# Selective scan, two layernorms and a ternary FFN: scratch tensors in load order, a new slot plan and past values taken directly

**Profile.** One profiled execution on the slowest core, in us unless ns is written; L12 is line 12 of the kernel. 1 busy time (PEld: TensorE's weight loads), 2 busy tenths in 40 slices (PEclk: granted clock), 3 DMA queues, 4 the chain that ended last, 5 costly groups with the idle time before them and its releaser, 6 DMA issues. The chain is left out here.

```text
span 906.9 us, 19671 instructions
## 1 busy us (share of the span) xinstructions
PE 724.2 (80%) x7202; PEld 616.5 (68%) x7202; DVE 762.5 (84%) x984; ACT 606.0 (67%) x1204; POOL 677.8 (75%) x651
## 2 busy tenths in 40 slices
PE   3357788797888879788887979798796979878885
PEld 1146677676777767677767767687776868777773
DVE  6149898989989898998989899898989889889981
ACT  3547486677758666875867687677767767676623
POOL 0038977787878778787878788787878878788980
PEclk8559999999999999999999999999999999999996
DMA  2796959595876949678784957778594877769100
GB/s 72 115 213 92 218 117 182 164 173 159 177 171 115 230 107 170 175 156 186 115 229 105 168 168 168 180 134 213 102 209 120 168 180 177 173 107 207 55 24 24
DMA packets 189061, 136.49 MB, mean 150 GB/s; under 512 B 85218, under 2 KB 168484, under 8 KB 188964
## 3 DMA queue, kind: packets, MB, share of 16 engines
q1 hardware_dynamic: 188964, 135.23, 68.7%
HBM read 111.59 MB, written 23.59 MB: 149 GB/s over the span
## 5 line engine op out<-in xcount | busy, mean ns | idle before, releaser
L410 POOL TENSOR_TENSOR states<-states,c_all 128x1024 f32<-128x1024 f32 x256 | 605.2, 2364 | 36.7
L689 DVE TENSOR_TENSOR_SCAN states<-decay,dbx 128x1024 f32<-128x1024 f32 x256 | 585.1, 2286 | 32.2 <-PE y L889 21.6
L861 PE MATMUL dbx<-b_diag,u_stack 128*128 128x64 bf16 x4096 | 282.5, 251 | 78.9 <-DVE states L689 57.7
L861 PEld LDWEIGHTS dbx<-b_diag,u_stack 128*128 128x128 bf16 x4096 | 251.9, 125 | 122.4 <-DVE states L689 65.6
L436 ACT ACTIVATE decay<-dtt,a_neg 128x508 f32<-128x508 f32 x512 | 333.9, 712 | 0.0
L889 PE MATMUL y<-ident,states 128*128 128x128 f32 x2048 | 277.4, 280 | 3.4 <-POOL states L410 3.4
L889 PEld LDWEIGHTS y<-ident,states 128*128 128x128 f32 x2048 | 241.2, 146 | 19.1 <-issue 8.9
L375 POOL TENSOR_TENSOR past<-a_first,states 128x8 f32<-128x8 f32 x192 | 41.6, 216 | 98.6 <-DVE states L689 97.7
L1002 PE MATMUL misc<-w_ffn,e_t 128*128 128x256 f32 x256 | 75.7, 420 | 0.0
L677 DVE TENSOR_TENSOR dbx<-dbx,past 128x8 f32<-128x8 f32 x256 | 40.8, 159 | 35.2 <-PE dbx L861 24.3
L514 ACT ACTIVATE a_first<-a_first 128x64 f32<-128x64 f32 x32 | 8.4, 263 | 88.4 <-POOL a_first L384 88.4
(11 more groups left out here) (73 smaller groups left out, 615.0 us busy)
## 6 DMA issues: line engine op xcount, KB each, us to landing
c_all<-c_scr SPq DMA_DIRECT2D x128, 512.0 KB, 7.6
u_stack<-u_scr SPq DMA_DIRECT2D x256, 128.0 KB, 5.2
u_scr<-u_parts SPq DMA_DIRECT2D x32, 384.0 KB, 6.0
xt<-in_x_t SPq DMA_DIRECT2D x16, 512.0 KB, 8.1
out_y<-xs SPq DMA_DIRECT2D x32, 256.0 KB, 4.5
b_diag<-b_scr SPq DMA_DIRECT2D x256, 8.0 KB
b_scr<-b_parts SPq DMA_DIRECT2D x16, 128.0 KB, 2.5
c_scr<-proj SPq DMA_DIRECT2D x16, 32.0 KB, 7.4
```

Source lines behind the costliest of these rows:

```text
L410: nc.gpsimd.tensor_tensor(h[:], h[:], c_all[:, g // H, ls], ALU.mult).then_inc(S["prod_ok"], 1)
L689: nc.vector.tensor_tensor_scan(out=states[r][:].rearrange("p g l -> p (g l)"), data0=decay[g][:, ls].rearrange("p g l -> p (g l)"), data1= ...
L861: last = nc.tensor.matmul(dbx[r][:, b, :, k * BL:(k + 1) * BL].rearrange("p g l -> p l g"), u_stack[c.par][:, blk, h * P:(h + 1) * P], b_d ...
```

**Old kernel.**

- three timed runs: 908.80, 909.73, 909.87 us
- profiled execution: its time, its span: 908.73 us, 906.9 us
- busy of the span: VectorE 84%, TensorE 80% (weight loads 68%), GpSimd 75%, ScalarE 67%
- scan, VectorE L689: 256 of 2286 ns, 585.1 us
- add of the past value, VectorE L677: 256 of 159 ns, 40.8 us
- product with C, GpSimd L410: 256 of 2364 ns, 605.2 us
- dbx matmuls, TensorE L861: 4096, 282.5 us
- dbx matmuls of one unit: a group of 16 takes 1.06 to 1.07 us in the timeline
- start of the first scan, of the last dbx matmul: 49.58 us, 875.7 us
- DMA: 136.49 MB in 189061 packets, 85218 of them under 512 bytes

**Reference program.**

```python
proj = x @ x_proj_w.T + x_proj_b                  # x: (4, 2048, 256)
dt_r, Bm, C = split(proj, [64, 16, 16])
dt = softplus(dt_r @ dt_proj_w.T + dt_proj_b)
dA = exp(dt[..., None] * A)                       # A = -exp(A_log): (256, 16)
dBX = (dt * x)[..., None] * Bm[:, :, None, :]
h[l] = dA[l] * h[l-1] + dBX[l]                    # along the sequence
y = einsum('bldn,bln->bld', h, C)
x = layernorm(x + y)
w = ternary_quantize(ffn_weight) * alpha
out = layernorm(x + x @ w.T + ffn_bias)
```

**Patch.**

- u_scr and b_scr get the order in which they are loaded: position in a block of 16, then block, part by part. The SBUF tiles u_parts, b_parts and b_diag have their dimensions reordered to match; the block index of the matmuls follows (u_blk, b_blk). A half chunk of u is saved in 3 DMAs (before: 1) and loaded in 3 (before: 8; copies of a part now come from one broadcast source). B is still loaded in 16 DMAs.
- GpSimd computes the past value of the unit two slots on only where one exists inside the chunk. At a chunk's end it writes the product straight into carry, and the copy to carry is gone; VectorE reads carry for the first unit of a stream. Where a sequence opens there is no add (16 of 256 units), and the scan waits for the matmuls alone.
- VectorE adds the past value right behind each scan, before all other pieces. The pairs of BATCH_NORM_STATS are spread over two slots; relu_plus no longer waits for w_t, less_rounded does, a slot later.
- The projection is done one slot before the chunk's slots and in slot 0 (EARLY 1, before 2), most of prep moves one or so slots later, the second half of post on TensorE one earlier; c_save moves from slot 15 to slot 1.
- Chunk indices are plain numbers (the unused register form is removed).

```diff
-EARLY = 2
+EARLY = 1
+STATS = {4: (0, 0, 0), 5: (0, 0, 1), 8: (0, 1, 0), 9: (0, 1, 1), 11: (1, 0, 0), 12: (1, 0, 1), 14: (1, 1, 0), 15: (1, 1, 1)}
...
-        u_parts = [sb(f"u_parts{q}", [P, QT, 3, D], BF16) for q in range(2)]
-        b_parts = sb("b_parts", [P, LT, PAIRS, N], BF16)
+        u_parts = [sb(f"u_parts{q}", [P, PARTS, QT, D], BF16) for q in range(2)]
+        b_parts = sb("b_parts", [P, PAIRS, LT, N], BF16)
-        b_diag = [sb(f"b_diag{k}", [P, NBL, BL, N], BF16) for k in range(2)]
+        b_diag = [sb(f"b_diag{k}", [P, BL, NBL, N], BF16) for k in range(2)]
...
             def b_load(c, part):
-                src = b_scr[rows(c)].rearrange("(k l) c n -> l c k n", l=BL)
                 for l in range(part * BL // 2, (part + 1) * BL // 2):
-                    sp.dma_start(b_diag[c.par][l:P:BL, :, l, :], src[l]).then_inc(S["b_in"], 16)
+                    sp.dma_start(b_diag[c.par][l:P:BL, l, :, :].rearrange("p b n -> p (b n)"),
+                                 b_scr[c.off, l].rearrange("k (c e) -> c k e", c=PAIRS)).then_inc(S["b_in"], 16)
...
             def u_load(c, q):
-                for p in range(PAIRS):
-                    sp.dma_start(u_stack[c.par][p * BL:(p + 1) * BL, q * (NBL // 2):(q + 1) * (NBL // 2), :],
-                                 src[UPART[p]]).then_inc(u_in[q], 16)
+                sp.wait_ge(u_out[q], c.times(16 * PARTS, 16 * PARTS))
+                for part in range(PARTS):
+                    p0, p1 = UPART.index(part), UPART.index(part) + UPART.count(part)
+                    src = u_scr[2 * c.off + q, part].rearrange("l k e -> l (k e)")
+                    sp.dma_start(u_stack[c.par][p0 * BL:p1 * BL, q * (NBL // 2):(q + 1) * (NBL // 2), :]
+                                 .rearrange("p b d -> p (b d)"),
+                                 src.unsqueeze(0).to_broadcast([p1 - p0, BL, NBL // 2 * D])).then_inc(u_in[q], 16)
...
-                    if ls == NLS - 1:
-                        nc.gpsimd.tensor_copy(carry[:, g, :], h[:, :, LS - 1]).then_inc(S["carry_ok"], 1)
...
             def scan(i, s):
-                    dve.wait_ge(S["first_ok"], n + 1)
+                    if has_past(c, ls):
+                        dve.wait_ge(S["first_ok"], ADDED[n + 1])
+                    else:
+                        dve.wait_ge(S["dbx_ok"], n + 1)
...
             def relu_plus(c, q):
                 dve.wait_ge(S["exp_z"], c.times(2, q + 1))
-                dve.wait_ge(S["w_z"], c.times(2, q + 1))
...
             def slot(i, s):
                 scan(i, s)
+                if at(i, s) is not None and walk(i, s, 1) is not None:
+                    add_past(*walk(i, s, 1))
                 for place in range(2):
-                    if place == 1 and at(i, s) is not None and walk(i, s, 1) is not None:
-                        add_past(*walk(i, s, 1))
...
             def fill(i, s):
-                    blk = ls * (LS // BL) + k
+                    u_blk = ls // QT * (NBL // 2) + k * QT + ls % QT
+                    b_blk = k * LT + ls
-                                                u_stack[c.par][:, blk, h * P:(h + 1) * P],
-                                                b_diag[c.par][:, blk, :, n0:n0 + GB],
+                                                u_stack[c.par][:, u_blk, h * P:(h + 1) * P],
+                                                b_diag[c.par][:, :, b_blk, n0:n0 + GB],
```

More of the change, by code:

```diff
@@ L65, with __init__ @@
 LATE = (1, 3)
+STATS = {4: (0, 0, 0), 5: (0, 0, 1), 8: (0, 1, 0), 9: (0, 1, 1), 11: (1, 0, 0), 12: (1, 0, 1), 14: (1, 1, 0), 15: (1, 1, 1)}
 LAST_SLOT = [6, 11, 14, UPC + 3]
 class Chunk:
-    def __init__(self, reg, off):
-        self.reg, self.off = reg, off
+    def __init__(self, off):
+        self.off = off
         self.par = off % 2
@@ L77, in __add__ @@
     def __add__(self, d):
-        return Chunk(self.reg, self.off + d)
+        return Chunk(self.off + d)
     def times(self, k, add=0):
-        if self.reg is None:
-            return k * self.off + add
-        return self.reg * (PERIOD * k) + (k * self.off + add)
+        return k * self.off + add
     def exists(self):
[L87 to L107, removed]
+        return 0 <= self.off < NCH
 def at(ch, s):
@@ L116, in at, with unit, ring, has_past @@
     return (ch, g, ls) if ch.exists() else None
-def walk(ch, s, d):
[L121 to L126, removed]
+PLACES = [(c, s) for c in range(NCH + 1) for s in range(UPC) if at(Chunk(c), s) is not None]
+NUMBER = {p: n for n, p in enumerate(PLACES)}
+UNITS = [at(Chunk(c), s) for c, s in PLACES]
+INNER = list(accumulate([0] + [ls > 0 for c, g, ls in UNITS]))
+ADDED = list(accumulate([0] + [ls > 0 or not c.opens for c, g, ls in UNITS]))
+def unit(ch, s):
+    return NUMBER[ch.off + s // UPC, s % UPC]
+def ring(ch, s, n):
+    return unit(ch, s) % n
+def has_past(c, ls):
+    return ls > 0 or not c.opens
+def crossings(c, g):
+    return STREAMS * (c.off - c.off // CPB - 1) + g + 1
+def walk(ch, s, d):
+    n = unit(ch, s) + d
+    return (Chunk(PLACES[n][0]), PLACES[n][1]) if 0 <= n < len(PLACES) else None
 def selective_scan_ternary_kernel(nc, x, x_t, xproj_t, xproj_b, dtw_t, dt_b, a_log, ffn_t, alpha, ffn_b,
@@ L207, in load_xt @@
             def load_xt(c):
-                if c.reg is not None or c.off >= 2:
+                if c.off >= 2:
                     sp.wait_ge(S["x_ps"], c.times(1, -1))
@@ L225, in b_save @@
                 sp.wait_ge(S["b3_ok"], c.times(1, 1))
-                sp.dma_start(b_scr[rows(c)].rearrange("(t p) c n -> p t c n", p=P), b_parts[:]).then_inc(S["b_out"], 16)
+                sp.dma_start(b_scr[c.off].rearrange("l k e -> k l e"),
+                             b_parts[:].rearrange("p c t n -> p (c t n)")).then_inc(S["b_out"], 16)
             def b_load(c, part):
@@ L231, in b_load @@
                     sp.wait_ge(S["b_out"], c.times(16, 16))
[L232 removed]
                 for l in range(part * BL // 2, (part + 1) * BL // 2):
[L234 removed]
+                    sp.dma_start(b_diag[c.par][l:P:BL, l, :, :].rearrange("p b n -> p (b n)"),
+                                 b_scr[c.off, l].rearrange("k (c e) -> c k e", c=PAIRS)).then_inc(S["b_in"], 16)
             def u_save(c, q):
[L237 removed]
                 sp.wait_ge(S["u3_ok"], c.times(2, q + 1))
[L239 to L240 removed]
+                for part in range(PARTS):
+                    sp.dma_start(u_scr[2 * c.off + q, part].rearrange("l k e -> k l e"),
+                                 u_parts[q][:, part].rearrange("p t d -> p (t d)")).then_inc(u_out[q], 16)
             def u_load(c, q):
[L244 to L249 removed]
+                sp.wait_ge(u_out[q], c.times(16 * PARTS, 16 * PARTS))
+                for part in range(PARTS):
+                    p0, p1 = UPART.index(part), UPART.index(part) + UPART.count(part)
[3 more added lines that the diff above has]
+                                 src.unsqueeze(0).to_broadcast([p1 - p0, BL, NBL // 2 * D])).then_inc(u_in[q], 16)
             def store(c, q):
@@ L260, in slot @@
                     c_load(i, 1, 1, unit(prev, 15) + 1 if prev.exists() else None)
+                if s == 1 and nxt.exists():
+                    c_save(nxt)
                 if s == 2 and (i + -2).exists():
@@ L286, in slot @@
                     c_load(nxt, 0, 3, unit(i, 11) + 1)
-                if s == 14 and (i + -1).exists():
-                    store(i + -1, 0)
-                if s == 12 and nxt.exists():
                     u_load(nxt, 1)
-                if s == 15 and two.exists():
-                    c_save(two)
+                if s == 14 and prev.exists():
+                    store(prev, 0)
                 if s == 15 and nxt.exists():
                     c_load(nxt, 1, 0, unit(i, 13) + 1)
-            first = Chunk(None, 0)
+            first = Chunk(0)
             load_xt(first)
@@ L334, in _ @@
                 for s in range(UPC):
-                    slot(Chunk(None, i), s)
+                    slot(Chunk(i), s)
             sp.wait_ge(S["stored"], 16 * 2 * NCH)
@@ L356, in take_past @@
             def take_past(i, s):
[L358 to L361, removed]
+                c, g, ls = at(i, s)
                 h, ng = g % H, g // H
[L363 to L376, removed]
+                end = states[ring(i, s, 4)][:, :, LS - 1]
+                if ls < NLS - 1:
+                    pool.wait_ge(S["afirst_ok"], c.times(2, 1 + (ls + 1) // QT))
+                    nc.gpsimd.tensor_tensor(past[:, ring(i, s + 2, 2), :], a_first[c.par][:, h, ng * G:(ng + 1) * G, ls + 1], end,
+                                            ALU.mult).then_inc(S["past_ok"], 1)
+                    pool.wait_ge(S["past_ok"], INNER[unit(i, s + 2) + 1])
+                elif (c + 1).exists() and not (c + 1).opens:
+                    pool.wait_ge(S["afirst_ok"], (c + 1).times(2, 1))
+                    nc.gpsimd.tensor_tensor(carry[:, g, :], a_first[(c + 1).par][:, h, ng * G:(ng + 1) * G, 0], end,
```

(103 more changed lines are left out.)

127 lines of the change are left out of this document (62 added, 65 removed).

**Effect.** Run time went up by 32.6%.

The changed kernel takes 1205.38 us against 909.26 us: the ratio is 1.3263, with a 95% interval of 1.3204 to 1.3322. It is a third slower. Both are medians of four timings.

The account below looks back on a forecast made before the run. The prediction took VectorE to bound the steady state and one queue the start. Its sum was 909.7 - 25 - 2.5 - 7 = 875 us, forecast as 879 with a little held back for new collisions, range 860 to 902 us.

Parts of the forecast that it names:

- the loads were priced by their issue: Queue at the start: three loads of u at 1.4 us each instead of eight in about 3.75 us, 2.4 us won per half.
- the steady share of 0.75: DMA engines in the steady state: their share of 0.75 falls, but nobody waits for it there.
- 25 of VectorE's waits: VectorE in the steady state: 25 us won of 49.4 us of waits, some of the rest coming back elsewhere.
- 2.5 of adds left out: VectorE where a sequence opens: 16 adds left out, 159 ns each, give 2.5 us.
- 7 at the start: Start, bound by one queue: shorter issue of u and B and faster landings, less two more saves per half, win 7 us.
- The three waits that the change aimed at: VectorE: the stats wait for FFN matmuls (26.2 us) mostly goes, w_t (14.0) goes, past (9.2) shrinks.
- the wait for y: VectorE in the steady state: this wait of 20.1 us was left standing.
- the two more saves: Queue at the start: two more saves per half, taken off the gain from shorter issue and landings.
- The rival that was named: TensorE reading b_diag at 1 KB stride: a unit's matmuls take 1.6 us, not 1.07; time near 925 us; slower 0.08.

**Why the prediction was wrong.**

The forecast was 879 us, within 860 to 902, and so somewhat faster than before. The changed kernel took 1205.38 us, against 909.26 before.

**The main cause.** The changed kernel is slow because each half chunk of u is loaded by three DMAs whose outermost dimension is the number of copies, 3 or 2. In stretches of them in which every compute engine is idle, the DMA share is 0.19 to 0.20, about 3 of 16 engines, at up to 27 GB/s for each. At the start the data are used 20.9 us after the first load is issued, where it was 10.6 us before, and TensorE waits 325.6 us for u in the whole run, where it waited 20.3. With eight loads of 16 partitions in their place, and nothing else altered, the kernel took 877.32 us where it took 1205.38. The three loads (with the new order of u and its three saves) put into the kernel before brought it from 910.16 to 1268.74 us; with eight loads in their place it took 911.00. And the changed kernel with eight loads without broadcast, but with 4 as the outermost dimension of the source, took 1021.73 us, at a share of 0.21 to 0.24 while the first half of u was loaded.

The Trainium skill, "DMA: Bandwidth & Descriptors", section "Why a DMA increments its semaphore by 16 and not by 1", states that the number of engines is the largest up to 16 that divides the slowest dimension of both access patterns, and that it is the lowest-numbered ones. By that rule 48 partitions against 3 copies give 3, 32 against 2 give 2, and 16 against 4 give 4, on overlapping engines. The traces agree in such idle stretches, with a mean share of 0.19 to 0.20 for the three loads together and 0.21 to 0.24 for the source of 4 groups; 0.13 just before a half lands fits the 2, but other transfers were under way there. Its section "Rules for kernel authors" names a leading broadcast as the case to avoid.

**Step that failed: the loads were priced by their issue.** The prediction counted 1.4 us for three loads against 3.75 for eight and called it a gain of 2.4 us for each half. The issue did get shorter, 2.22 us for 3.77. But a load's price is its issue and its landing, and the landing was taken to get shorter with longer pieces. From the first issue to the first matmul that uses the half it went from 10.6 to 20.9 us. The diff shows what had to be asked about: a source of [3, 16, 4096], with the copies in front.

**Step that failed: the DMA share.** The prediction said that the steady share of 0.75 falls and that nobody waits for it. It fell to 0.40, and all engines waited in the end for DMAs. The share is a mean over 16 engines: 0.19 with every compute engine idle is not spare capacity, it is about three engines at work and the others with nothing to do.

**The rest of the sum, tested with eight loads.** The prediction counted 34.5 us as won: 25 of VectorE's waits, 2.5 of adds left out, 7 at the start. The changed kernel with eight loads took 877.32 us, 32.8 less than the kernel before beside it. That is close, but by luck and not by these terms. The waits of VectorE from 100 to 840 us in that run:

```profile
DVE states L678 <- PE y L880: 47.6, 68, 1.4
DVE states L678 <- ACT decay L416: 11.7, 28, 0.6
DVE dbx L663 <- PE dbx L852: 1.1, 1, 1.1
```

The three waits that the change aimed at, 49.4 us before (26.2 for the FFN matmuls that feed the stats, 14.0 for w_t, 9.2 for the past value), are gone entirely. But the wait for y, which the prediction left standing at 20.1 us, rose to 47.6, and one for decay of 11.7 is new: 69.5 us of named waits became 59.3. The prediction had foreseen that some would come back elsewhere, and counted 25 us as kept; 39 of the 49 came back and 10 were kept. VectorE as a whole gained 34.3 us of span, half by idle time (144.4 to 127.3 us) and half by busy time (762.5 to 745.3). The second half was foreseen only as 2.5 us of adds left out. The adds gave 3.6 (40.8 to 29.8 + 7.4), and the 64 tiny shift instructions fell from 20.3 to 12.2 us. Before, about half of them stood right behind a scan and took 0.43 to 0.46 us there, and those behind an add 0.15 to 0.16:

```profile
402.56 0.15 DVE L677 TENSOR_TENSOR dbx<-dbx,past 128x8 f32<-128x8 f32 x1
402.62 0.15 DVE L761 SCALAR_TENSOR_TENSOR shift<-moments,rstd 128x2 f32<-128x2 f32 x1
...
416.56 2.29 DVE L689 TENSOR_TENSOR_SCAN states<-decay,dbx 128x1024 f32<-128x1024 f32 x1
418.76 0.46 DVE L761 SCALAR_TENSOR_TENSOR shift<-moments,rstd 128x2 f32<-128x2 f32 x1
```

With eight loads none stands behind a scan, and nearly all take 0.15 to 0.16 us:

```profile
443.38 0.16 DVE L663 TENSOR_TENSOR dbx<-dbx,past 128x8 f32<-128x8 f32 x1
443.43 0.16 DVE L756 SCALAR_TENSOR_TENSOR shift<-moments,rstd 128x2 f32<-128x2 f32 x1
```

The other 5 us of busy time are not assigned.

**The start, 7 us foreseen, gave nothing.** Its rows in the changed kernel with eight loads:

```profile
34.06 1.86 SPq L243 DMA_DIRECT2D u_scr<-u_parts  x3
38.37 3.57 SPq L251 DMA_DIRECT2D u_stack<-u_scr  x8
...
49.58 3.55 SPq L251 DMA_DIRECT2D u_stack<-u_scr  x8
```

```profile
50.35 2.29 DVE L678 TENSOR_TENSOR_SCAN states<-decay,dbx 128x1024 f32<-128x1024 f32 x1 [20.89 <-PE dbx L852]
```

The first scan is at 50.35 us; it was at 49.58. The prediction counted the two more saves against the gain, but not what they do to the first load, which waits for the landing of the last: it is issued 4.3 us after the save begins, where it was 2.9. The shorter issue of B's sixteen loads (9.82 for 10.36 us) doesn't make up for it, as they also begin 0.77 us later (24.20 for 23.43).

**The rival that was named didn't happen.** The prediction's way to a slower kernel was b_diag, read by TensorE with 1 KB between positions. At full clock a dbx group takes 1.06 us as before, and the median matmul is 247 ns in both. With eight loads and B put back as it was, the kernel took 874.23 us against 877.32, no difference that can be told. So the time ended on the slower side by a way that the prediction didn't have.

What stays open: how the 33 us of gain with eight loads divide between the slots and the past values, as no run has them apart.

**What to carry to other kernels.**

Before DMAs are merged, look at the outermost dimension of both sides. Here 16 put all 16 engines to work, and 4, 3 and 2 only about as many. A broadcast placed in front turned eight loads on 16 engines into three on 2 or 3, and for 1.5 us saved at the issue of each half the data came 10.3 us later (20.9 for 10.6 us at the start). In a profile, a DMA share that stands flat near 2/16, 3/16 or 4/16 while an engine waits for a DMA is the sign to look for; the GB/s divided by that number of engines, beside the 25 to 27 measured here, says whether so few engines can be the whole of it.

**What the runs showed of the hardware.**

- With few engines at work, a DMA engine moved at best 25 to 27 GB/s with 8 KB rows: 54 at a share of 0.13, 82 at 0.20, 98 at 0.24. It is not always so much: 57 GB/s at 0.19. The Trainium skill, "DMA: Bandwidth & Descriptors", section "Specifications", has about 27 GiB/s for one, which is 29 GB/s; the best here is a little below.
- Sixteen engines did not give sixteen times that. With eight loads, 143 and 131 GB/s were moved at a share of 1.13 and 1.06, some 8 or 9 GB/s for an engine, and a half was used 10.0 us after its issue, where it took 20.9 us on three. Why stays open.
- Transfers on few engines go with slow ones issued behind them. The broadcast loads of C, 512 KB each, landed in a median of 17.2 us in the changed kernel, 7.6 before and 7.1 with eight loads, though nothing in them was altered. The load of xt, issued ahead of a half of u in the changed kernel, landed in 5.7 us; issued behind it, with the three loads put into the kernel before, in 21.4.
- TensorE's granted clock was lower too. TensorE was idle from 632.6 to 645.38 us; the granted clock was 1.00 up to 636 us, and from 638 us on it was 0.50, the level of 1.2 GHz. The two groups of work that follow take nearly twice their usual 1.06 and 1.04 us:

```profile
636.00:638.00 2.00, 0.00 (x0) 0.00 (x0) 0.00 (x0) 0.00 (x0) 2.00 (x1) 0.70 0.20 82
638.00:640.00 2.00, 0.00 (x0) 0.00 (x0) 0.00 (x0) 0.00 (x0) 0.09 (x1) 0.50 0.73 248
```

```profile
645.38 1.89 PE L854 MATMUL dbx<-b_diag,u_stack 128*128 128x64 bf16 x16 [12.79 <-DMA u_stack<-u_scr]
...
647.92 1.92 PE L882 MATMUL y<-ident,states 128*128 128x128 f32 x8
```

  The mean granted clock was 0.858 against 0.944 before and 0.956 with eight loads, and TensorE's busy time 764.1 us against 711.4 with eight loads. Not every stall shows it: in the first one, 24.12 us up to 59.98 us, the granted clock stood at 1.00.
- Reordering rows into long pieces (the new order of u alone, eight loads) took the packets from 189061 to 131973 and the DMA share of a steady stretch from 0.75 to 0.68, and moved the time by 0.1%: fewer packets brought nothing where hardly anything waited for the DMA engines (20.3 us of TensorE's waits).
